# A decoder layer's ending: the last fourth Walsh-Hadamard stage moved from VectorE to TensorE

**Profile.** The page is one execution under the profiler, slowest core; times in us unless marked ns, Lnnn a source line. Parts: engine busy times, 40 slices in busy tenths (PEclk is TensorE's granted clock), DMA queues, the critical chain, the costliest instruction groups (busy, mean ns, idle before and its releaser), DMA issues.

```text
span 1139.2 us, 15420 instructions
## 1 busy us (share of the span) xinstructions
PE 1039.7 (91%) x5078; PEld 623.5 (55%) x5078; DVE 875.1 (77%) x1503; ACT 572.3 (50%) x1262; POOL 313.8 (28%) x212
## 2 busy tenths in 40 slices
PE   6968988598999999899999999999999999989786
PEld 4536546444675456635674467446754567335554
DVE  3339866997889878787798778978898788856694
ACT  3351457435564546354645555455645464457454
POOL 0005322443214420442136121631144204401000
PEclk9989998889999999999999999999999999999898
DMA  8976887352007210432036201620062105322001
GB/s 326 397 282 173 243 295 311 94 140 75 19 20 171 75 70 19 112 113 93 1 70 172 92 2 44 177 95 19 20 172 74 51 19 124 100 74 75 1 1 38
DMA packets 64147, 126.64 MB, mean 111 GB/s; under 512 B 6336, under 2 KB 39360, under 8 KB 60096
## 3 DMA queue, kind: packets, MB, share of 16 engines
q1 hardware_dynamic: 62048, 110.92, 31.9%
q10 hardware_dynamic: 2016, 14.68, 3.8%
HBM read 71.05 MB, written 20.97 MB: 81 GB/s over the span
## 4 chain that ended last, share of the span: by engine, by line
PE 63%; DVE 16%; ACT 7%; issue 6%; DMA 5%; POOL 2%; SPq 1%; DVEq 0%; ACTq 0%; POOLq 0%
PE bank L499 33%; PE bank L807 5%; PE bank L761 4%; PE bank L622 4%; PE bank L840 4%; DVE work L1639 3%; DMA work<-in_ffn 2%; PE bank L682 2%; PE bank L513 2%; PE bank L798 2%; POOL work L2055 1%; DVE work L1768 1%; DVE work L1769 1%; DVE work L1559 1%; PE bank L829 1%
## 5 line engine op out<-in xcount | busy, mean ns | idle before, releaser
L499 PE MATMUL bank<-work,wp 128*128 128x256 f32 (+2 forms) x960 | 222.4, 386 | 4.6 <-DVE work L1559 2.6
L499 PEld LDWEIGHTS bank<-work,wp 128*128 128x128 f32 (+2 forms) x960 | 171.8, 183 | 47.8 <-issue 16.4
L2032 POOL TENSOR_TENSOR work<-work 128x512 f32<-128x512 f32 x64 | 70.5, 1122 | 387.1 <-DVE work L1586 387.1
L2041 POOL TENSOR_TENSOR work<-work 128x1024 f32<-128x1024 f32 x60 | 142.4, 2375 | 99.7 <-DMA work<-work 99.7
L1639 DVE TENSOR_TENSOR_SCAN work<-bank,work 128x256 f32<-128x256 f32 x240 | 161.2, 733 | 9.7 <-POOL work L2041 3.9
L761 PE MATMUL bank<-gv,work 128*128 128x512 f32 x256 | 119.5, 604 | 2.3 <-ACT work L1196 2.1
L499 PE MATMUL bank<-wf,work 128*128 128x512 bf16 x512 | 116.7, 380 | 4.8 <-DVE work L1752 2.2
L499 PE MATMUL bank<-gv,work 128*128 128x512 f32 x256 | 117.2, 602 | 0.2
L1184 ACT ACTIVATE work<-bank,st 128x64 f32<-128x64 f32 x256 | 76.2, 323 | 70.3 <-DVE st L1702 69.9
L499 PEld LDWEIGHTS bank<-wf,work 128*128 128x128 bf16 x512 | 47.8, 98 | 68.5 <-DVE work L1752 5.8
L807 PE MATMUL bank<-wp,work 128*128 128x128 f32 x512 | 71.1, 288 | 12.8 <-ACT work L1229 12.8
(11 more groups left out here) (164 smaller groups left out, 1616.5 us busy)
## 6 DMA issues: line engine op xcount, KB each, us to landing
work<-work SPq DMA_DIRECT2D x240, 128.0 KB, 2.4
gv<-g_scratch SPq DMA_DIRECT2D x16, 1024.0 KB, 5.8
gv<-v_scratch ACTq DMA_DIRECT2D x14, 1024.0 KB, 5.1
wf<-in_pairs SPq DMA_DIRECT2D x7, 1792.0 KB, 8.4
v_scratch<-wf SPq DMA_DIRECT2D x64, 128.0 KB, 6.7
g_scratch<-gv SPq DMA_DIRECT2D x8, 1024.0 KB, 8.5
xin<-in_x SPq DMA_DIRECT2D x8, 512.0 KB, 3.9
work<-in_ffn SPq DMA_DIRECT2D x1, 4096.0 KB, 27.3
```

Of the source, the lines that this page charges most:

```text
L499: last = mm(dst, l, r, start=(n == 0), stop=(n == len(pairs_) - 1), **kw)
L2032: g.tensor_tensor(a, a, xT[:, 2 * j:2 * j + 2, 1:C + 1], ALU.add).then_inc(s["mixed"], 1)
L2041: g.tensor_tensor(kv, kv, kT[:, m, :].unsqueeze(1).to_broadcast([P, 4, C]), ALU.mult).then_inc(s["kv_ready"], 1)
```

**Timings so far.**

| | us |
|---|---|
| median of 3 runs (lowest, highest) | 1141.09 (1140.85, 1142.51) |
| time of the profiled execution | 1141.01 |
| its span | 1139.2 |
| PE busy in the span | 1039.7 (91%) |
| DVE busy | 875.1 (77%) |
| ACT busy | 572.3 (50%) |
| mean granted TensorE clock, share of full speed | 0.971 |

**Reference program.**

```python
def fwht(x):                       # over the last dimension, n = 2048
    h = 1
    while h < n:
        x = x.reshape(-1, n // (2 * h), 2, h)
        a, b = (x[..., 0, :], x[..., 1, :])
        x = jnp.stack([a + b, a - b], axis=-2).reshape(-1, n)
        h *= 2
    return x * (1.0 / np.sqrt(n))

def act_quant(x):                  # per token
    scale = 128 / jnp.clip(jnp.max(jnp.abs(x), axis=-1, keepdims=True), 1e-5)
    return jnp.clip(jnp.round(x * scale), -128, 127) / scale
...
gate = bitlinear(x, w_gate)
...
# silu(gate) * up goes through fwht, act_quant and the product with the ternary w_down
```

**Change tried.**

1. In chunk n, DVE does stages 0, 1 and 2 alone. The fourth stage becomes part of PE's product: each output block is the sum, in PSUM, of two products (`had` with the even block, and `had` or its negative `had_minus` with the odd one), 8 matmuls in a group of four blocks instead of 4. The buffers of a tile swap roles, and transposes wait for stage 3 of 3. ACT makes `had_minus` once, at the start of `ending`.
2. In chunk k's tile 1, DVE does the cross attention's residual and norm statistics (`k_cross_out`, `joined`) ahead of the fourth stage, whose halves stand on either side of `scale_shift`. `k_out(k, 0)` stands before DVE's `k_round(n)`.
3. PE computes the first gate and up group of chunk n before chunk k's last hadamard part; ACT and DVE take it at the matching place.
4. ACT does the first two parts of `k_hadamard(n, 1)` before `k_round_y(n, 0)`; DVE does `k_round_y(n, 0)` before `k_out(k, 1)`.
5. The scaling of the last tile is split by columns: ACT takes the lower 1024, DVE the upper 1024. The clamp is done in two halves too, and PE's transposes of the lower half wait for that half alone.

```diff
@@ TensorE, k_hadamard
                 def turned(j):
-                    if j % 2 == 0:
-                        pe.wait_ge(s["bfly"], n * (5 * CT) + 5 * i + 4 + j // 2)
+                    if is_last(n):
+                        pe.wait_ge(s["bfly"], stages_done(n, i, 3))
+                    elif j % 2 == 0:
+                        pe.wait_ge(s["bfly"], stages_done(n, i, 4 + j // 2))
...
                 def product(j):
...
-                    for a in range(4):
-                        last = mm(ps[:, a * P:a * P + P], hT[:, j % 2, a * P:a * P + P], had, start=True, stop=True)
+                    if is_last(n):
+                        pe.wait_ge(s["had_minus"], 1)
+                        for a in range(4):
+                            even, odd = (hT[:, j % 2, c * P:c * P + P] for c in (a // 2 * 2, a // 2 * 2 + 1))
+                            mm(ps[:, a * P:a * P + P], even, had, start=True, stop=False)
+                            last = mm(ps[:, a * P:a * P + P], odd, had_minus if a % 2 else had, start=False, stop=True)
+                    else:
+                        for a in range(4):
+                            last = mm(ps[:, a * P:a * P + P], hT[:, j % 2, a * P:a * P + P], had, start=True, stop=True)
@@ TensorE, k_y_turned
+                    if is_last(n) and i == 1 and k == 1:
+                        pe.wait_ge(s["qb_done"], CT * NCH + 1)
@@ TensorE, ending
                 k_quantized(n)
+                k_gate_up(n, 0, range(0, 1))
                 k_hadamard(k, 1, range(2, 3))
-                k_gate_up(n, 0, range(0, 4))
+                k_gate_up(n, 0, range(1, 4))
@@ ScalarE, k_round_y
+                if is_last(n) and i == 1:
+                    yy = yy[:, 0:FF // 2]
@@ ScalarE, ending
+                act.wait_ge(s["og_done"], 2 * n + 2)
+                f(had_minus, had, ACT.Copy, scale=-1.0).then_inc(s["had_minus"], 1)
...
                 k_quantized(n)
+                k_silu(n, 0, range(0, 1))
                 k_hadamard(k, 1, range(2, 3))
-                k_silu(n, 0, range(0, 2))
+                k_silu(n, 0, range(1, 2))
...
                 k_hadamard(n, 0)
+                k_hadamard(n, 1, range(0, 2))
                 k_round_y(n, 0)
-                k_hadamard(n, 1)
+                k_hadamard(n, 1, range(2, 3))
@@ VectorE
+            def k_round_last_y(n):
+                yy = turned_units(n, 1)
+                lo, hi = slice(0, FF // 2), slice(FF // 2, FF)
+                ve.wait_ge(*scaled(n, SMALL["ysc1"]))
+                after(v.tensor_scalar(yy[:, hi], yy[:, hi], scale(n).ysc[:, 1:2], MAGIC, ALU.mult, ALU.add))
+                ve.wait_ge(*filled("back", n, "yT", 0, 1))
+                ve.wait_ge(s["yq_done"], CT * n + 2)
+                v.tensor_scalar(qb[:, lo], yy[:, lo], -MAGIC, QB - 1.0, ALU.add, ALU.min).then_inc(s["qb_done"], 1)
+                v.tensor_scalar(qb[:, hi], yy[:, hi], -MAGIC, QB - 1.0, ALU.add, ALU.min).then_inc(s["qb_done"], 1)
@@ VectorE, ending
-                for stage in range(4):
+                for stage in range(3):
                     k_butterfly(k, 1, stage)
                 k_cross_out(n, h, 1)
                 joined(n, sk, "b", 2, 1)
+                k_butterfly(k, 1, 3, range(0, 1))
                 scale_shift(n, sk, "b", 2, 1)
+                k_butterfly(k, 1, 3, range(1, 2))
                 k_scales(n)
+                k_out(k, hk, 0)
                 k_round(n)
-                k_out(k, hk, 0)
-                k_scale_y(k, 1)
-                k_gated(n, 0, range(0, 2))
+                k_scale_y(k, 1, range(0, 2))
+                k_gated(n, 0, range(0, 1))
+                k_scale_y(k, 1, range(2, 4))
+                k_gated(n, 0, range(1, 2))
                 k_round_y(k, 1)
                 k_gated(n, 0, range(2, 4))
-                for stage in range(4):
+                for stage in range(3):
                     k_butterfly(n, 0, stage)
                     k_gated(n, 1, range(stage, stage + 1))
-                for stage in range(4):
+                k_gated(n, 1, range(3, 4))
+                for stage in range(3):
                     k_butterfly(n, 1, stage)
                 k_scale_y(n, 0)
+                k_round_y(n, 0)
                 k_out(k, hk, 1)
-                k_round_y(n, 0)
                 k_scale_y(n, 1)
-                k_round_y(n, 1)
+                k_round_last_y(n)
```

More of the change, by code:

```diff
@@ L155, in decoder_layer @@
         rkb = area(RB, 512).rearrange("p (m t) -> p m t", m=2)
+        had_minus = area(RB, P)
         sq = [rkb, tmp]
@@ L287, in halls, with summed, turned_units, stages_done @@
             return last_hh if is_last(n) and i == 0 else hh
+        def summed(n, i):
+            return halls(n, i)[1 if is_last(n) else 0]
+        def turned_units(n, i):
+            return halls(n, i)[0 if is_last(n) else 1]
+        def stages_done(n, i, k):
+            return n * (5 * CT) + (3 if is_last(n) else 5) * i + k
         Use = namedtuple("Use", "bank full freed before again")
@@ L335, in decoder_layer @@
                  "og_done", "mx_done", "rc_done", "attn_done", "small", "small_last", "qm_done", "xq_done",
-                 "bfly", "yq_done", "qb_done"]
+                 "bfly", "yq_done", "qb_done", "had_minus"]
         s = {n: sem(n) for n in names}
@@ L797, in turned @@
                     for a in range(4):
-                        last = nc.tensor.transpose(ps[:, a * P:a * P + P], halls(n, i)[0][:, (4 * j + a) * P:(4 * j + a) * P + P], ident)
+                        last = nc.tensor.transpose(ps[:, a * P:a * P + P], summed(n, i)[:, (4 * j + a) * P:(4 * j + a) * P + P], ident)
                     last.then_inc(done, 1)
@@ L1234, in product @@
                     ps, free = job.bank, job.freed
-                    f(halls(n, i)[1][:, 512 * j:512 * j + 512], ps[:], ACT.Copy).then_inc(free, 1)
+                    f(turned_units(n, i)[:, 512 * j:512 * j + 512], ps[:], ACT.Copy).then_inc(free, 1)
                 if 0 in parts:
@@ L1250, in k_round_y @@
                 act.wait_ge(*scaled(n, SMALL[f"ysc{i}"]))
-                yy = halls(n, i)[1]
+                yy = turned_units(n, i)
+                if is_last(n) and i == 1:
+                    yy = yy[:, 0:FF // 2]
                 f(yy, yy, ACT.Identity, bias=magic, scale=scale(n).ysc[:, i:i + 1]).then_inc(s["yq_done"], 1)
@@ L1752, in k_gated, with k_butterfly @@
                     v.tensor_tensor(halls(n, i)[0][:, 512 * j:512 * j + 512], sl[:, j % 2, :], ps[:], ALU.mult).then_inc(free, 1)
-            def k_butterfly(n, i, k):
+            def k_butterfly(n, i, k, halves=range(2)):
                 width = P * (8 >> k)
                 if k > 0:
-                    ve.wait_ge(s["bfly"], n * (5 * CT) + 5 * i + k)
+                    ve.wait_ge(s["bfly"], stages_done(n, i, k))
                 else:
@@ L1766, in k_butterfly, with k_scale_y @@
                 dst = buf[1 - k % 2].rearrange("p (g a t) -> p g a t", a=2, t=width)
-                for g in [slice(0, 4), slice(4, 8)] if k == 3 else [slice(0, 1 << k)]:
+                for g in [slice(4 * half, 4 * half + 4) for half in halves] if k == 3 else [slice(0, 1 << k)]:
                     v.tensor_tensor(dst[:, g, 0, :], src[:, g, 0, :], src[:, g, 1, :], ALU.add)
                     v.tensor_tensor(dst[:, g, 1, :], src[:, g, 0, :], src[:, g, 1, :], ALU.subtract).then_inc(s["bfly"], 1)
-            def k_scale_y(n, i):
-                count[0] = 7 + 9 * i
+            def k_scale_y(n, i, parts=range(4)):
+                count[0] = 7 + 9 * i + parts[0]
                 _, _, _, _, tc, yf, yam, ysc, yfac, ypart = scale(n)
-                yy = halls(n, i)[1]
+                yy = turned_units(n, i)
                 yi = yam[:, i:i + 1]
-                for j in range(4):
+                for j in parts:
                     ve.wait_ge(*read_out("back", n, "y", i, j))
@@ L1780, in k_scale_y @@
                     count[0] += 1
+                if parts[-1] < 3:
+                    return
                 ve.wait_ge(*scaled(n, count[0]))
@@ L1793, in k_round_y @@
                     ve.wait_ge(*filled("back", n - 1, "yT", 1, 1))
-                v.tensor_scalar(qb, halls(n, i)[1], -MAGIC, QB - 1.0, ALU.add, ALU.min).then_inc(s["qb_done"], 1)
+                v.tensor_scalar(qb, turned_units(n, i), -MAGIC, QB - 1.0, ALU.add, ALU.min).then_inc(s["qb_done"], 1)
+            def k_round_last_y(n):
[7 more added lines that the diff above has]
+                v.tensor_scalar(qb[:, hi], yy[:, hi], -MAGIC, QB - 1.0, ALU.add, ALU.min).then_inc(s["qb_done"], 1)
             def k_out(n, h, i):
```

**Outcome.** The kernel needs nearly the same time, 0.40% less.

| | before | changed |
|---|---|---|
| median of 20 runs (lowest, highest), us | 1142.96 (1137.08, 1146.47) | 1138.33 (1134.50, 1142.27) |
| ratio, 95% interval | 1 | 0.9960 (0.9947 to 0.9972) |
| span of the profiled execution, us | 1139.2 | 1138.5 |

A forecast was written before the change was run, and what follows sets the result against it. PE bounds the kernel up to about 1056 us, then DVE and turns between engines, with PE taking over the ending. The last turning comes 5.2 us sooner (1125.3 instead of 1130.48), the rest unchanged: 1136.0 us, range 1134.0 to 1138.8.

The forecast's parts named there:

- DVE's gain is not the end's, PE takes over: In the ending: DVE would finish near 1104 instead of 1112 us, but PE then bounds, tile 0's transposes starting near 1100.6.
- The doubled product takes 1.8 us: PE's last-chunk products: one doubled product takes 1.8 us where two plain ones took 2.06 with their start.
- Tile 0 needs 9.1 us, tile 1 10.2 us: PE's transposes and doubled products in the last chunk: 9.1 us and 10.2 us, ACT's rounding of tile 0 delaying tile 1.
- The butterflies begin 2 to 3 us sooner: Last chunk's butterflies on DVE, which began at 1090.49 us, start 2 to 3 us earlier through earlier norm and first gate.
- Part of the gain is the clock: Tile 1's products on PE: run at clock 0.50 after 6 us idle before; that idle time is gone now.
- The last turning comes 5.4 us after tile 0's instead of 6.0, since the rounding is done under PE's down product: Turning of the last rounded values: 5.4 us after tile 0's, bound by PE's down product, so at 1125.3 instead of 1130.48.
- The strongest way to a slower kernel: Both tiles' doubled products meet PE's clock at half and take twice their 14.2 us, ending near 1150 us; slower: 0.03.

**Why the forecast came out right, and what it had wrong.**

The forecast was 1136.0 us from 1141.1, a gain of 5.1 us. The measured ratio is 0.9960 (0.9947 to 0.9972), a gain of 4.6 us, and in the trace the stretch from the last chunk's first attention product to the end fell from 103.53 to 99.22 us. Direction and range held. The account of where the gain comes from had a gap, and the sum was too favourable in three terms: it had the last turning of rounded values 5.2 us sooner, and counted from that attention product it came 4.27 us sooner.

**The main cause.** The gain is made by the order of the work and the split of the last rounding, not by the move of the fourth stage to PE. With the order around the last roundings and the split rounding alone, the kernel took 0.9955 of the time before (0.9936 to 0.9974), and the part of the ending from the last chunk's first butterfly on fell from 48.71 to 44.29 us, 4.4 us. The sooner layer norm and first gate alone gave 0.9965 (0.9949 to 0.9981), and brought that first butterfly 3.0 us sooner, 1.7 us in the trace of the change, where PE's clock fell in that stretch. The sum in PSUM alone made the kernel slower, 1.0029 (1.0012 to 1.0046). Taken back out of the change, it gave 0.9935 (0.9913 to 0.9956), and the part from the first butterfly on took 44.50 us instead of 46.08. So the change is 4.3 us shorter in the trace as 1.7 of norm and gate, 4.2 of order and split rounding (48.71 to 44.50), less 1.6 for the sum. That the sum costs inside the change too rests on one trace of each kernel: the intervals of the two ratios overlap a little.

**"DVE's gain is not the end's, PE takes over."** Right, and the most useful step. With the fourth stage on neither engine, the part from the last chunk's first butterfly on took 40.50 us. With it on DVE it takes 44.50, with it on PE 46.08: the move takes 4.0 us off the path and puts 5.6 us on. By the durations of the same instructions, 1.6 of the 4.0 are the clock of tile 1's first products, since with the stage on DVE they come after a wait of 2.14 us for it. The forecast counted PE's longer path into its sum but never asked what the rest would give without it, so it did not see that one part of the change works against the others.

**"The doubled product takes 1.8 us."** Right: a group of 16 instructions runs in 1.78 us at full clock, 0.22 for each fp32 product of 128x128. The Trainium skill, in TensorE: Matmul & The Clock Gate, section LDWEIGHTS (loading the stationary operand), gives the load as columns divided by 1.2 in ns, 107 ns for 128 columns, which for two loads makes an estimate of 0.21 us. The trace's 0.22 agrees with it, but no run here parts the load from the product itself, so that the load sets the pace is not shown.

**"Tile 0 needs 9.1 us, tile 1 10.2 us."** These are the terms most clearly mis-sized: tile 0's stretch on PE took 9.4 us, and tile 1's 10.7. In tile 1, ACT rounds tile 0 for 2.08 us ahead of the copy that PE's last group needs, and PE is idle for 0.93 us. The forecast named this delay and made it too small. With the transposes of tile 0 1.7 us sooner instead of 1.9, these three terms leave the turning of tile 0's rounded values 3.6 us sooner instead of 4.6.

**"The butterflies begin 2 to 3 us sooner."** Too much by the trace of the change: 1.68 us. The granted clock explains it. From 1074 to 1083 us it was 0.82 and 0.79 there, part of it at the lower level of 1.2 GHz, and a product group of four blocks took 1.92 us where it takes 1.06. In three kernels with the same order of work in that stretch, one of them with the same code to the last instruction, the clock stayed at 1.00, 2.4 GHz, and the butterflies began 3.03 us sooner than before. How often the changed kernel runs the one way or the other is not known: each kernel has one trace. The Trainium skill, in the same page under Part 1: The HAM clock gate, says that the number of products which run at the lower clock as PE gets going varies from run to run of one kernel. These traces show the like in the middle of a kernel: the same stretch took 1.35 us more in one execution than in three others.

**"Part of the gain is the clock."** Right, by a longer way than the forecast named. With PE kept busy by matmuls that nobody reads, in the 6 us in which the kernel before leaves it idle, the stretch to the end was 1.75 us shorter and tile 1's first product group took 1.06 instead of 2.08 us. That is what this clock was worth at least, since the useless matmuls themselves held the group up by some 0.4 us (an estimate from the traces); the ratio, 0.9991 (0.9976 to 1.0006), can't tell it from nothing. In the whole change the clock was 1.00 from 1083 us on, and no single part brings that. The PSUM sum alone left PE idle for 4.03 us, the clock fell to 0.50, and a doubled group took 3.6 us. With ACT's order and the fourth stage still on DVE, the wait right before tile 1's first product group shrank to 0.25 us, but PE had waited 2.14 us for DVE ahead of the transposes, and the group still took 2.08 us, in two kernels (granted clock 0.57 around it in the one, 0.70 in the other over a longer stretch). Only with both, and with the fourth stage on neither engine, were both waits under 0.4 us and the clock 1.00. So the move of the fourth stage has a share in the clock too; it is already counted in the 4.0 us above.

**"The last turning comes 5.4 us after tile 0's instead of 6.0, since the rounding is done under PE's down product."** Right: 5.31 against 5.98. With the order and the split rounding but without the sum in PSUM, it took 2.12 us from the start of the last rounding to the turning instead of 3.48.

**The strongest way to a slower kernel** was both tiles' doubled products at half clock, near 1150 us. It did not come in the change, but the kernel with the sum alone had it for one group of tile 1 and was slower for it.

**What to carry to other kernels.**

Before work is moved from a busy engine to one that looks idle, count both in the stretch where it lands: here 4.0 us left the path and 5.6 us entered it, on an engine that waited 5.98 us in the kernel before, mostly because another engine's list had a rounding ahead of two copies. Mending such orders, with the split of the last rounding, was the whole gain. When a change has several parts, time each alone and the whole without each; a bundle that is faster can hold a part that is slower.

Where executions differ by several us from causes far upstream, compare traces from a common instruction near the change to the end, and cut that stretch once more where the parts separate.

**What the runs showed of the hardware.**

- Executions of one program on one core spread from 1137.1 to 1146.5 us (20 runs of the kernel before). The traces of the kernel before and of the changed one put the same late instruction 3.6 us apart and yet differ by 0.7 us in their spans.
- TensorE's granted clock fell in one execution of the same order of work and not in others: between the last chunk's layer norm and first gate it was 1.00 in three traces and 0.82 and 0.79 in a fourth, which cost 1.35 us on the path. In all four traces with the older order of that stretch it fell to 0.50.
- Idle engine time has a price beyond itself: after 5.98 us of idle time, the next product group of four blocks took 2.08 us instead of 1.06 to 1.16, and with the idle time filled by useless matmuls, 1.06. A shorter wait was followed by the same: in two kernels PE waited 2.14 us, ran one group of transposes, waited 0.25 or 0.23 us more, and the product group took 2.08 us.
